# One-core adaLN transformer block with 16-head attention and routed experts: loads reordered at the start, ten fills ahead of the scores, two heads per strip of sums, no ninth projection

## The chip, the cores and the metric

The kernel runs on one core of one Trainium2 chip. The metric is the device time of one execution in microseconds (us), lower is better. Engines are named as in the profile: PE (TensorE, matmuls; PEld its weight loads), DVE (VectorE), ACT (ScalarE), POOL (GpSimd), SP (SyncE, which only issues DMAs here).

## The reference

Eight batches of 512 tokens of 128 channels go through one block. All weights of the four attention projections are binarised (sign times mean magnitude of a row). A modulation of six rows per batch comes from SiLU(c) @ wmod.

```python
h = layernorm(x) * (1 + ca) + sa
q, k, v = binlinear(h, Wq, bq), binlinear(h, Wk, bk), binlinear(h, Wv, bv)   # 16 heads of 8
att = softmax(q @ k.T * 8 ** -0.5)                     # 512 x 512 for each head and batch
x = x + ga * binlinear(att @ v, Wp, bp)
h = layernorm(x) * (1 + cb) + sb
shared = (silu(h @ sg.T) * (h @ su.T)) @ sd.T
w = top-2 of 8 experts by sigmoid(h @ router.T + bias), scores normalised to sum 1
x = x + gb * (shared + sum over the chosen experts of w * expert(h))
```

## The kernel before

Every engine has its own program, written out by hand, and they meet through semaphores. The stages are: a start, a loop of eight batches of attention (unrolled), and the feed-forward part (shared expert, then the routed experts' units), which the change does not touch apart from the normalisation of the last sums.

**Queries and keys.** q and k of a batch are computed in float32 and split into three bfloat16 parts each (`first_part` on DVE, line 336; `split_qk` on DVE for batch 0 and on POOL for all later ones, line 343). SP stores the parts to DRAM (`store_parts`, line 395: three DMAs of 128 KB each for q and for k) and loads them back stacked (`load_stack`, line 418): for each group of four heads three DMAs into `qs` and three into `ks`, so that 72 rows hold all nine products of parts. Two more rows of the stack take the negative row maximum in two parts. For batch 0 ACT stores k and loads the first group's keys (lines 733 to 740).

**Two passes over the scores.** A fill (`max_scores`, line 1285) is two matmuls that write the scores of 256 queries of one head to one of two `mx` banks; DVE reduces it to maxima (`maxima`, line 886). There are 32 fills per batch. Four heads' maxima are transposed (`max_T`), split in two (`split_max`) and spread by SP into the query stack (`spread_max`, units m0 to m3). The second pass (`scores`, line 1297) writes score minus maximum, transposed, to the banks `st`; ACT takes the exponential (line 705); `products` (line 1311) multiplies with v.

**Slots.** A batch has 16 slots of one group of four heads and 128 keys each. In a slot PE issues scores 0 and 1, a fill, whatever unit the slot has (`between`), score 2, a fill, score 3, and the products of the slot before. The fills run two groups ahead: slot n fills for the group eight slots later. Sixteen fills of batch 0 precede the first slot. `AT_SLOT` names the unit of each slot; all units pass through one PSUM bank, `misc`, in the order of this list, and `use` counts them. Projections are made two batches ahead; batch 6 makes those of a ninth batch, whose x is batch 0's.

**Sums.** v carries a column of ones, so `products` gives numerator and denominator. The four heads of a group write four strips of 32 partitions of one bank over four slots; ACT copies the bank out (`evacuate_y`), PE transposes it (`y_T`, four transposes), DVE divides (`normalise_y`), so four times per batch (y0 to y3).

**The queues around it.** In each batch SP issues, in order: the row m1, group 0's stacks of the next batch, x, m2, group 1's stacks, the x after next, m3, group 2's, the store of q two batches on, m0 of the next batch, group 3's, the store of k. POOL scatters a batch's 512 x 2 routed rows (`scatter`, eight indirect DMAs) after that batch's successor has split its q and k, so at the turn to the batch after it.

Of the kernel before, what the change touches and what calls it, by code (L numbers as in the profile page):

```python
# [11 lines left out]
P = 128  # L12
B, T, C = 8, 512, 128
H = 16
# [4 lines left out]
SLOTS = G * TT  # L19
E, I = 8, 256  # L20
# [21 lines left out]
def adaln_block(nc: bass.Bass, x, Wq, bq, Wk, bk, Wv, bv, Wp, bp, sh_gate, sh_up, sh_down,  # L42
                gate_w, up_w, down_w, router_w, routing_bias, c, wmod, out):
    ctx = ExitStack()
    with ctx:
# [6 lines left out]
        def sem(name):  # L52
# [44 lines left out]
        y_rden = sb("y_rden", [P, TT, HG])  # L97
# [83 lines left out]
        q_dram = [nc.dram_tensor(f"q_parts{i}", (DH, PARTS, H, T), BF16).ap() for i in range(2)]  # L181
# [4 lines left out]
        k_dram = [nc.dram_tensor(f"k_parts{i}", (PARTS, DH, H, T), BF16).ap() for i in range(2)]  # L186
# [4 lines left out]
        c_loaded = sem("c_loaded")  # L191
        consts_ready = sem("consts_ready")
# [90 lines left out]
        OF_BEFORE = ("y3", "yT", "out", "h2T", "lg", "rank")  # L283
        OF_AFTER = ("v", "ln1", "q", "k", "m0")
        FIRST = [u for n, slot in enumerate(AT_SLOT) for u in slot + ["rows"] * (n == 3) if u not in OF_BEFORE]
        LAST = [u for u in STEADY if u not in OF_AFTER]
# [14 lines left out]
        def use(b, what):  # L301

            if b.const == -1:
                return BEFORE.index(what)
            if b.const == 0:
                return len(BEFORE) + FIRST.index(what)
            steady = len(BEFORE) + len(FIRST) + (b.n - 1) * len(STEADY)
            return steady + (LAST if b.const == B - 1 else STEADY).index(what)

        ROW_DMAS = 16 * M_PARTS  # L310
# [21 lines left out]
        def group_ahead(b, g):  # L332

            return (b, g + 2) if g + 2 < G else (b.plus(1), g + 2 - G)

        def first_part(dve, b, i, done):

            if b.const > 0:
                dve.wait_ge((q_stored, k_stored)[i], 48 * b.n)
# [14 lines left out]

        two_ones = 1.0 + 0x3F80 * 2.0 ** -23
# [5 lines left out]
        def fill_values(eng, i):  # L361
# [3 lines left out]
            eng.memset(vs[i][:, :, :, DH], 1.0).then_inc(v_ready[i], 1)  # L365
# [10 lines left out]
        def _(sp):  # L376
            for i, w in enumerate((Wq, Wk, Wv, Wp)):
                sp.dma_start(w_nat[:, i, :], w).then_inc(w_loaded, 16)
            sp.dma_start(x_in[:], x[0].rearrange("(t p) c -> p t c", p=P)).then_inc(x_in_loaded, 16)
            sp.dma_start(c_nat[:], c).then_inc(c_loaded, 16)  # L380
# [3 lines left out]
            sp.dma_start(router_nat[:], router_w).then_inc(c_loaded, 16)  # L384
# [5 lines left out]
            def load_x(b):  # L390

                sp.wait_ge(ln1_ready, TT * b.n)
                sp.dma_start(x_in[:], x[bass.ds(b.n % B, 1)].rearrange("o (t p) c -> p (o t) c", p=P)).then_inc(x_in_loaded, 16)

            def store_parts(b, i):
# [5 lines left out]
                dram, stored = ((q_dram[b.par].rearrange("d i h t -> i d h t"), q_stored), (k_dram[b.par], k_stored))[i]  # L401
                for j in range(PARTS):
                    sp.dma_start(dram[j].rearrange("d h t -> h d t"), qk_parts[i][:, j, :]).then_inc(stored, 16)

            def load_q_stack(b, g):
# [5 lines left out]
                sp.wait_ge(q_stored, 48 * (b.n + 1))  # L411
                for j in range(PARTS):
                    r = j * PARTS * DH
                    sp.dma_start(qs[b.par][r:r + PARTS * DH, HG * g:HG * (g + 1), :],
                                 q_dram[b.par].rearrange("d i h t -> (d i) h t")[:, HG * g:HG * (g + 1), :]
                                 ).then_inc(stack_loaded[b.par][g], 16)

            def load_stack(b, g):

                load_q_stack(b, g)  # L420
                sp.wait_ge(k_stored, 48 * (b.n + 1))
                for i in range(PARTS):
                    sp.dma_start(ks[b.par][i:PROD:PARTS, HG * g:HG * (g + 1), :],
# [1130 lines left out]
```

## Time and profile before

| | us |
|---|---|
| median of 3 runs | 778.0 |
| lowest and highest of them | 775.58 and 785.37 |
| profiled execution, its own time | 778.23 |
| span of the profiled execution | 776.5 |
| TensorE granted clock, mean over the span | 0.938 |

PE is busy for 650.0 us of the span, DVE for 527.3, ACT for 419.7, POOL for 275.9. A matmul's end is modelled in the profile and matmuls overlap, so a busy PE is not one at its peak. Busy shares are averages over stages of different kinds; what a change in one stage is worth is read from that stage. The chain of waits follows the last instruction back to what released it, step by step. The busy times by stretch are cut here at the start of the first score matmul of a slot, so a row is the time of whole slots.

### The profile page before, as it was taken

Reading aid. Unit: us, or ns where it says so; the run is one execution under the profiler, and the core shown is the slowest. Engines: PE = TensorE matmul, PEld = TensorE weight load, DVE = VectorE, ACT = ScalarE, POOL = GpSimd, SP = SyncE. Lnnn points to the kernel's source line nnn. Section 1 sums busy time; section 2 is a strip of 40 time slices with the busy share of each in tenths; the row PEclk is TensorE's granted clock in tenths of the full one; section 3 lists DMA queues with packets and bytes.
Section 4 is the critical chain, followed back from the end, with each engine's and each line's share of the span. In section 5 each row is a group of like instructions: output and inputs, shape, how many; then the busy total and the mean of one; then the engine's idle time right before and its main releaser. Section 6 shows DMA issues by size and latency. Waiting matters only on the chain.

```text
span 776.5 us, 13264 instructions
## 1 busy us (share of the span) xinstructions
PE 650.0 (84%) x3722; PEld 309.3 (40%) x3723; DVE 527.3 (68%) x1206; ACT 419.7 (54%) x857; POOL 275.9 (36%) x322
## 2 busy tenths in 40 slices
PE   3479999997998999799899799979998988897820
PEld 1213333332332333233233233223465977776720
DVE  5396888985886888588588678854468644444427
ACT  2115777764775686576467558748632444433320
POOL 6030032405225143241422514333334445545445
PEclk9977999998999899899799979989999999999975
DMA  2412131222223142222223313212302222222239
GB/s 85 142 54 65 46 103 54 74 77 79 59 78 94 44 104 66 58 72 67 80 58 88 84 33 89 58 31 90 104 7 67 71 58 64 63 65 62 65 88 246
DMA packets 62628, 58.13 MB, mean 75 GB/s; under 512 B 10437, under 2 KB 55655, under 8 KB 62576
## 3 DMA queue, kind: packets, MB, share of 16 engines
q1 hardware_dynamic: 57540, 47.95, 22.5%
q0 software_dynamic: 4352, 8.47, 3.4%
q10 hardware_dynamic: 684, 1.08, 0.4%
q8 instruction: 25, 0.41, 0.2%
q14 instruction: 27, 0.22, 0.1%
HBM read 38.95 MB, written 18.77 MB: 74 GB/s over the span
## 4 chain that ended last, share of the span: by engine, by line
PE 59%; DVE 19%; issue 7%; ACT 6%; DMA 3%; another core or an unknown queue 2%; SPq 1%; ACTq 1%; DVEq 0%; POOL 0%; POOLq 0%
PE pv L1319 12%; PE st L1308 11%; PE mx L1293 10%; PE st L1486 10%; DVE neg_max L891 9%; ACT pt L705 4%; PE misc L1198 3%; PE mx L1423 2%; PE pv L1495 2%; PE misc L1495 2%; PE misc L1227 1%; DVE ln L867 1%; PE st L1433 1%; DVE x L1190 1%
## 5 line engine op out<-in xcount | busy, mean ns | idle before, releaser
L891 DVE TENSOR_REDUCE neg_max<-mx 128x2 f32<-128x1024 f32 x256 | 306.3, 1216 | 102.7 <-PE mx L1293 76.2
L705 ACT ACTIVATE pt<-st 128x512 f32<-128x512 f32 x496 | 282.4, 598 | 160.2 <-PE st L1308 122.2
L1308 PE MATMUL st<-qs,ks 74*128 74x512 bf16 x496 | 177.9, 401 | 29.5 <-issue 20.7
L1293 PE MATMUL mx<-ks,qs 72*128 72x512 bf16 x512 | 164.7, 405 | 20.4 <-DVE neg_max L891 13.1
L1319 PE MATMUL pv<-pt,vs 128*32 128x512 f32 x1024 | 144.0, 636 | 0.4 <-ACT pt L705 0.4
L1308 PEld LDWEIGHTS st<-qs,ks 74*128 74x128 bf16 x496 | 40.9, 100 | 170.8 <-ACT pt L705 98.6
L650 POOL DMA_INDIRECT results<-qs,home_u x72 | 71.9, 999 | 83.9 <-ACT qs L818 64.9
L1486 PE MATMUL st<-vs 128*128 128x128 f32 x576 | 78.3, 279 | 19.0 <-DVE vs L1142 13.0
L1293 PEld LDWEIGHTS mx<-ks,qs 72*128 72x128 bf16 x512 | 48.9, 102 | 88.8 <-DVE neg_max L891 32.5
L1486 PEld LDWEIGHTS st<-vs 128*128 128x128 f32 x576 | 70.0, 192 | 23.5 <-ACT vs L805 14.0
L611 POOL DMA_INDIRECT routed<-rec,row_u x64 | 63.5, 993 | 43.8 <-DVE row_u L970 25.7
L349 POOL TENSOR_TENSOR qk_r<-qk_f,qk_parts 128x512 f32<-128x512 f32 x16 | 18.6, 1163 | 151.5 <-DVE qk_parts L341 151.4
L1142 DVE TENSOR_TENSOR vs<-vs,st 128x256 f32<-128x256 f32 x72 | 30.0, 417 | 60.5 <-ACT vs L811 57.1
L811 ACT ACTIVATE vs<-st 128x256 f32<-128x256 f32 x72 | 27.8, 387 | 71.0 <-PE st L1486 58.8
L1319 PEld LDWEIGHTS pv<-pt,vs 128*32 128x32 f32 x1024 | 20.5, 110 | 55.3 <-issue 39.6
L1154 DVE COPY vs<-qs 128x512 f32 x72 | 32.3, 450 | 14.9 <-issue 9.6
L577 POOL TENSOR_SCALAR ve<-mv 128x4 f32<-128x4 f32 x17 | 3.8, 225 | 100.8 <-DVE mv L862 85.0
L595 POOL TENSOR_TENSOR ln<-ln,mod_now 128x512 f32<-128x512 f32 x8 | 10.1, 1268 | 60.7 <-DVE ln L867 60.7
L1423 PE MATMUL mx<-h2T,shared_w 128*128 128x512 f32 x64 | 29.9, 600 | 1.9 <-DVE pt L1044 1.9
L1495 PE MATMUL pv<-ks,vs 128*128 x144 | 23.8, 288 | 3.0 <-ACT qs L818 2.2
L1227 PE MATMUL misc<-hT,wT 128*128 128x512 f32 x36 | 22.4, 709 | 3.6 <-ACT hT L682 2.9
L710 ACT ACTIVATE y_strips<-pv 128x512 f32<-128x512 f32 x32 | 19.1, 597 | 11.1 <-PE pv L1319 11.0
(174 smaller groups left out, 720.4 us busy)
## 6 DMA issues: line engine op xcount, KB each, us to landing
qs<-q_parts SPq DMA_DIRECT2D x96, 96.0 KB
ks<-k_parts SPq DMA_DIRECT2D x93, 96.0 KB
ks<-routed SPq DMA_DIRECT2D x72, 65.0 KB
q_parts<-qk_parts SPq DMA_DIRECT2D x27, 128.0 KB, 2.4
k_parts<-qk_parts SPq DMA_DIRECT2D x24, 128.0 KB
x_in<-L_attn_x SPq DMA_DIRECT2D x10, 256.0 KB, 3.0
x_ep<-L_attn_x SPq DMA_DIRECT2D x8, 256.0 KB, 2.9
qs<-results SPq DMA_DIRECT2D x8, 256.0 KB, 4.7
```

The source lines that it names most:

```text
L611: pool.indirect_dma_start(out=routed_dram, out_offset=bass.IndirectOffsetOnAxis(ap=row_u[:, k, t:t + 1], axis=0), in_=rec[b.par][:, k, t, ...
L650: pool.indirect_dma_start(out=result_dram, out_offset=bass.IndirectOffsetOnAxis(ap=home_u[:, slot:slot + 1], axis=0), in_=y_u[slot], in_of ...
L705: act.activation(pt[n % 2][:, hh, :], score_bank(b, n, hh), ACT.Exp, scale=SCALE).then_inc(exp_done, 1)
L891: dve.tensor_reduce(neg_max[g % 2][:, hh, 2 * half:2 * half + 2], mx_bank[half][:], AX_X, ALU.max, negate=True).then_inc(mx_free, 1)
L1154: dve.tensor_copy(w_unit[slot % WRING], gate_up[:].rearrange("p e i -> p (e i)")[:, bass.ds(first, 2 * I)]).then_inc(w_ready, 1)
L1227: pe.matmul(misc[:], wT[:, i, :], hT[:], start=True, stop=True).then_inc(misc_full, 1)
L1293: last = pe.matmul(mx_bank[half][:, t, :], qs[b.par][0:PROD, h, q0:q0 + P], ks[b.par][0:PROD, h, :], start=True, stop=True)
L1308: pe.matmul(score_bank(b, n, hh), ks[b.par][0:STACK, h, j * P:(j + 1) * P], qs[b.par][0:STACK, h, :], start=True, stop=True).then_inc(st_f ...
L1319: last = pe.matmul(pv_bank[32 * hh:32 * (hh + 1), :], vs[b.par][:, j, HG * g + hh, :], pt[n % 2][:, hh, :], start=(j == 0), stop=(j == TT ...
L1423: last = pe.matmul(mx_bank[j][:, which, :], shared_w[:, IC * which + j, :], h2T[:, T * b:T * (b + 1)], start=True, stop=True)
L1486: last = pe.matmul(st_bank[slot % 2][:, m * P:(m + 1) * P], w_unit[slot % WRING][:, m * P:(m + 1) * P], xuT[slot % 2], start=True, stop=True)
L1495: last = pe.matmul((pv_bank, misc)[slot % 2][:, 0:C], act_u[slot % WRING][:, j * P:(j + 1) * P], down[:].rearrange("p e j c -> p (e j c)") ...
```

## The change

At the start, x is issued first and c, the router and wmod go on ACT's queue. c's transposes, SiLU and the first modulation rows come ahead of the weights' transposes; the statistics of batch 0 come ahead of the weights' signs; the memset of the keys' ones moves behind the first normalisation. The parts of q and k of batch 0 are stored for the first head group alone, its stacks are loaded, and then the rest is stored. k's parts are stored with one DMA in a layout of head, channel, part, token; the roles of q and k in the order of the stacked rows are exchanged, so that key rows are loaded in pieces of one head (1 KB) and query rows in pieces of four heads (4 KB), with a step of three partitions.

Ten fills precede the first slot in place of sixteen, and slots 0 to 5 of batch 0 take three fills each (one, then two). A fill's wait for its group's stacks stands at the group's first fill instead of the head of the slot.

v's columns are laid out so that the even group of a pair of groups has its 9 columns first and the odd group the next 9, with zeros elsewhere; two groups then accumulate into the same strips over eight slots, and evacuation, transposes and division run twice per batch (y0, y1). v is evacuated by two activations.

Batch 6 makes no ninth batch's projections, and the loads, splits and stores that belonged to them go.

```diff
+YG = 2
+Y_SLOTS = SLOTS // YG
+V_STEP = DH + 1
...
-        BEFORE = ["wT", "c", "mod", "ln1_0", "q_0", "k_0", "v_0", "ln1_1", "q_1", "k_1", "shared1", "shared2", "m0"]
+        BEFORE = ["c", "mod", "wT", "ln1_0", "q_0", "k_0", "v_0", "ln1_1", "q_1", "k_1", "shared1", "shared2", "m0"]
...
-        AT_SLOT = [["v"], ["m1"], ["y3"], ["yT"], ["out"], ["m2"], ["y0"], ["ln1"], ["q"], ["m3"], ["h2T"], ["y1"],
-                   ["lg", "m0"], ["y2"], ["k"], ["rank"]]
+        AT_SLOT = [["v"], ["m1"], ["y1"], ["yT"], ["out"], ["m2"], [], ["ln1"], ["q"], ["m3"], ["h2T"], ["y0"],
+                   ["lg", "m0"], [], ["k"], ["rank"]]
...
+        FIRST_FILLS, CATCH_UP = 10, 6
+        def fills_at(b, n):
+            if b.const == 0 and n < CATCH_UP:
+                f = FIRST_FILLS + 3 * n
+                return [f], [f + 1, f + 2]
+            f = 2 * (SLOTS * b.n + n + SLOTS // 2)
+            return ([f], [f + 1]) if f < 2 * SLOTS * B else ([], [])
+        def m_slots(first):
+            return (2, 5, 9) if first else (1, 5, 9)
...
+        def value_rows(i, r):
+            return vs[i][:].rearrange("p t (y r s) e -> p (t y) r s e", y=YG, r=2)[:, :, r, :, V_STEP * r:V_STEP * (r + 1)]
...
         def _(sp):
+            sp.dma_start(x_in[:], x[0].rearrange("(t p) c -> p t c", p=P)).then_inc(x_in_loaded, 16)
             for i, w in enumerate((Wq, Wk, Wv, Wp)):
                 sp.dma_start(w_nat[:, i, :], w).then_inc(w_loaded, 16)
-            sp.dma_start(x_in[:], x[0].rearrange("(t p) c -> p t c", p=P)).then_inc(x_in_loaded, 16)
-            sp.dma_start(c_nat[:], c).then_inc(c_loaded, 16)
...
-                dram, stored = ((q_dram[b.par].rearrange("d i h t -> i d h t"), q_stored), (k_dram[b.par], k_stored))[i]
-                for j in range(PARTS):
-                    sp.dma_start(dram[j].rearrange("d h t -> h d t"), qk_parts[i][:, j, :]).then_inc(stored, 16)
+                if i == 0:
+                    for j in range(PARTS):
+                        sp.dma_start(q_dram[b.par][j].rearrange("d h t -> h d t"), qk_parts[0][:, j, :]).then_inc(q_stored, 16)
+                else:
+                    sp.dma_start(k_dram[b.par].rearrange("h d i t -> (h d) i t"), qk_parts[1][:]).then_inc(k_stored, 16)
...
                 for j in range(PARTS):
                     r = j * PARTS * DH
+                    sp.dma_start(ks[b.par][r:r + PARTS * DH, HG * g:HG * (g + 1), :],
+                                 k_dram[b.par].rearrange("h d i t -> (d i) h t")[:, HG * g:HG * (g + 1), :]
...
             load_x(B1)
-            store_parts(B0, 0)
+            sp.wait_ge(parts_ready, 1)
+            store_q_heads(0, HG)
+            sp.wait_ge(q_stored, 16 * PARTS)
             load_q_stack(B0, 0)
+            store_q_heads(HG, H)
...
         def _(act):
-            act.dma_start(wmod_sb[:], wmod).then_inc(c_loaded, 16)
+            act.dma_start(c_nat[:], c).then_inc(c_loaded, 16)
+            act.dma_start(router_nat[:], router_w).then_inc(c_loaded, 16)
+            act.dma_start(wmod_sb[:], wmod).then_inc(wmod_loaded, 16)
...
-                act.activation(vs[b.par][:, :, :, 0:DH], misc[:].rearrange("p (t h d) -> p t h d", t=TT, d=DH),
-                               ACT.Copy).then_inc(misc_free, 1)
+                v = misc[:].rearrange("p (t r s d) -> p t r s d", r=2, s=HG, d=DH)
+                act.activation(value_rows(b.par, 0)[:, :, :, 0:DH], v[:, :, 0], ACT.Copy)
+                act.activation(value_rows(b.par, 1)[:, :, :, 0:DH], v[:, :, 1], ACT.Copy).then_inc(misc_free, 1)
...
-            for j in range(PARTS):
-                act.dma_start(k_dram[0][j].rearrange("d h t -> h d t"), qk_parts[1][:, j, :]).then_inc(k_stored, 16)
+            act.dma_start(k_dram[0][0:HG].rearrange("h d i t -> (h d) i t"), qk_parts[1][0:HG * DH]).then_inc(k_stored, 16)
...
+            act.dma_start(k_dram[0][HG:H].rearrange("h d i t -> (h d) i t"), qk_parts[1][HG * DH:P]).then_inc(k_stored, 16)
...
-                dve.reciprocal(y_rden[:], y[:, :, :, DH]).then_inc(rden_ready, 1)
+                dve.reciprocal(y_rden[:], y[:, :, :, DH:DH + V_STEP + 1:V_STEP]).then_inc(rden_ready, 1)
...
-            stats1(B0)
             layer_norm1(B0)
+            fill_keys(dve, 0)
             stats1(B1)
...
-            for hh in range(HG):
-                maxima(B0, 0, hh)
-            maxima(B0, 1, 0, (0,))
+            maxima(range(FIRST_FILLS - 1))
             split_max(B0, 0, use(AHEAD, "m0"))
-            maxima(B0, 1, 0, (1,))
-            for i, w in enumerate("qk"):
-                first_part(dve, B1, i, use(AHEAD, w + "_1"))
-            for hh in range(1, HG):
-                maxima(B0, 1, hh)
+            maxima(range(FIRST_FILLS - 1, FIRST_FILLS))
...
-                if j == 0 and (b.const > 0 or g > 0):
-                    pe.wait_ge(y_evacuated, G * b.n + g)
+                if n % Y_SLOTS == 0 and (b.const > 0 or g > 0):
+                    pe.wait_ge(y_evacuated, YG * b.n + g // 2)
                 for hh in range(HG):
                     last = pe.matmul(pv_bank[32 * hh:32 * (hh + 1), :], vs[b.par][:, j, HG * g + hh, :], pt[n % 2][:, hh, :],
-                                     start=(j == 0), stop=(j == TT - 1))
+                                     start=(n % Y_SLOTS == 0), stop=(n % Y_SLOTS == Y_SLOTS - 1))
...
-                    if n == 5 and not last:
+                    if n == 5 and b.const < B - 2:
                         layer_norm1(b.plus(2))
```

## Rows read from the trace of the kernel before

**Rows 1.** The page: its head, and the chain that ended last, by engine.
```profile
span 776.5 us, 13264 instructions
...
PE 59%; DVE 19%; issue 7%; ACT 6%; DMA 3%; another core or an unknown queue 2%; SPq 1%; ACTq 1%; DVEq 0%; POOL 0%; POOLq 0%
```

**Rows 2.** Chain of waits, 0 to 70 us: start us, us, what.
```profile
2.17 3.42 DMA w_nat<-L_attn_Wp
...
9.88 0.61 ACT wT L668
...
14.01 1.13 PE misc L1198 x4
...
24.06 0.70 DVE qk_parts L353
...
26.11 4.05 DMA k_parts<-qk_parts
...
32.60 4.11 DMA ks<-k_parts
...
36.76 1.89 PE mx L1293 x4
...
49.76 0.04 DVE m_rows L902
```

**Rows 3.** Stretch: length, then busy PE, PEld, DVE, ACT, POOL; clock; DMA; GB/s.
```profile
57.34:68.09 10.75, 10.75 (x34) 4.40 (x33) 7.56 (x16) 5.05 (x9) 1.41 (x3) 0.50 0.20 53
68.09:82.09 14.00, 13.50 (x71) 3.36 (x68) 10.62 (x16) 10.05 (x18) 0.69 (x1) 0.98 0.21 62
96.17:99.28 3.11, 3.01 (x21) 0.78 (x17) 2.99 (x3) 2.27 (x4) 0.00 (x0) 1.00 0.06 11
...
327.24:334.46 7.22, 6.70 (x42) 2.10 (x38) 7.15 (x18) 5.04 (x9) 1.27 (x2) 1.00 0.28 81
334.46:351.28 16.82, 16.63 (x99) 6.08 (x95) 14.42 (x20) 13.91 (x25) 9.14 (x11) 1.00 0.29 81
351.28:366.62 15.34, 14.24 (x88) 5.15 (x85) 13.21 (x36) 10.30 (x19) 0.40 (x1) 1.00 0.23 66
468.74:472.44 3.70, 3.70 (x23) 1.24 (x19) 3.43 (x4) 2.96 (x6) 3.50 (x3) 1.00 0.03 10
```

**Rows 4.** The same view: slots 2, 3 of batch 4, most of batch 7's.
```profile
309.19:323.51 14.32, 9.63 (x44) 3.15 (x41) 6.84 (x13) 4.85 (x9) 5.56 (x7) 0.76 0.24 66
...
505.00:512.00 7.00, 3.96 (x25) 1.54 (x22) 3.00 (x4) 1.84 (x4) 4.33 (x5) 1.00 0.16 49
```

**Rows 5.** Timeline of the start: start us, us, engine, line, operation, tiles.
```profile
1.69 3.47 DVE L359 MEMSET ks<- 32x4096 f32 x1 [1.56 <-PEq L1545]
...
50.06 1.22 SPq L448 DMA_DIRECT2D qs<-m_rows  x2
```

**Rows 6.** DMA issues: tiles, queue, count, KB each, median us to landing.
```profile
q_parts<-qk_parts SPq DMA_DIRECT2D x27, 128.0 KB, 2.4
...
qs<-m_rows SPq DMA_DIRECT2D x64, 4.0 KB, 1.7
```

**Rows 7.** Groups by line, whole span: busy us, mean ns; idle before, releasers.
```profile
L891 DVE TENSOR_REDUCE neg_max<-mx 128x2 f32<-128x1024 f32 x256 | 306.3, 1216 | 102.7 <-PE mx L1293 76.2 <-remote 18.9 <-issue 4.4
...
L811 ACT ACTIVATE vs<-st 128x256 f32<-128x256 f32 x72 | 27.8, 387 | 71.0 <-PE st L1486 58.8 <-issue 7.4 <-remote 4.7
...
L710 ACT ACTIVATE y_strips<-pv 128x512 f32<-128x512 f32 x32 | 19.1, 597 | 11.1 <-PE pv L1319 11.0
...
L867 DVE TENSOR_SCALAR ln<-x_in,mv,rstd 128x128 f32<-128x128 f32 x36 | 9.9, 330 | 1.6 <-POOL rstd L579 1.6
...
L910 DVE TENSOR_TENSOR y_tok<-misc,y_rden 128x128 f32<-128x128 f32 x32 | 9.3, 291 | 1.1
...
L908 DVE RECIPROCAL y_rden<-misc 128x16 f32<-128x16 f32 x32 | 7.9, 246 | 12.4 <-PE misc L1198 8.0 <-remote 4.4
L341 DVE CAST qk_parts<-qk_f 128x512 bf16<-128x512 f32 x18 | 7.8, 438 | 2.5 <-ACT qk_f L690 2.5
```

More of the change, by code:

```diff
@@ L185, in adaln_block @@
         gb_dram = nc.dram_tensor("gb_rows", (B, C), F32).ap()
[L186 removed]
+        k_dram = [nc.dram_tensor(f"k_parts{i}", (H, DH, PARTS, T), BF16).ap() for i in range(2)]
         w_loaded = sem("w_loaded")
@@ L759, in body @@
                         act.activation(mod_rows.rearrange("p k c -> p (k c)"), misc[0:B, :], ACT.Copy).then_inc(misc_free, 1)
-                    if n == 8 and not last:
+                    if n == 8 and b.const < B - 2:
                         evacuate_qk(b.plus(2), 0, use(b, "q"))
@@ L763, in body @@
                         evacuate_yT(use(b, "yT"))
-                    if n == 7 and not last:
+                    if n == 7 and b.const < B - 2:
                         project_in(b.plus(2), use(b, "ln1"))
@@ L884, in layer_norm2, with maxima @@
                 normalise(x1_tile(b), mv2, rstd2, rstd2_ready, ln2, ln2_ready, b)
-            def maxima(b, g, hh, halves=(0, 1)):
-                for half in halves:
-                    fill = 2 * HG * (G * b.n + g) + 2 * hh + half
-                    dve.wait_ge(mx_full, fill + 1)
+            def maxima(fills):
+                for f in fills:
+                    b, g, hh, half = fill_of(f)
+                    dve.wait_ge(mx_full, f + 1)
                     dve.tensor_reduce(neg_max[g % 2][:, hh, 2 * half:2 * half + 2], mx_bank[half][:], AX_X, ALU.max,
@@ L1032, in body @@
                         (likeliest, choose)[n - 13](b.plus(-1))
-                    if n < 8 or not last:
-                        maxima(*group_ahead(b, n // TT), n % TT, (1,))
+                    maxima(fills[1])
                     if n == 12 and not last:
@@ L1217, in _ @@
             last.then_inc(misc_full, 1)
+            free(use(AHEAD, "wT"))
+            pe.wait_ge(setup_dve, 7)
+            transposes(lambda i: w_nat[:, i, :]).then_inc(misc_full, 1)
             def ln1_T(b, done):
@@ L1288, in max_scores @@
                 fill = 2 * HG * (G * b.n + g) + 2 * hh + half
+                if hh == 0 and half == 0:
+                    pe.wait_ge(stack_loaded[b.par][g], STACK_DMAS * (b.half + 1))
                 if b.const > 0 or g > 0 or hh > 0:
@@ L1342, in modulation_rows @@
                 pe.matmul(misc[0:B, :], silu_T[:], wmod_sb[:, 2 * C:6 * C], start=True, stop=True).then_inc(misc_full, 1)
-            for fill in range(2 * 2 * HG):
-                g, hh, half = fill // (2 * HG), fill // 2 % HG, fill % 2
-                if fill % (2 * HG) == 0:
-                    pe.wait_ge(stack_loaded[0][g], STACK_DMAS)
-                max_scores(B0, g, hh, half)
+            for fill in range(FIRST_FILLS):
+                max_scores(*fill_of(fill))
                 if fill == 1:
```

198 lines of the change are left out of this document (107 added, 91 removed).

## Prediction

> **What bounds the kernel now.** I read the page first. The span is 776.5 us inside an execution of 778.23 us, so 1.7 us lie around it, and that execution stands 0.2 us over the median of 778.0. The chain that ended last goes 59% through TensorE and 19% through VectorE [rows 1], so neither engine alone is the bound. I therefore read by stage. The kernel has three: a start until the first score matmul at 57.34 us, eight attention batches of 16 slots, and the feed-forward part, which the change leaves alone.
>
> The chain of waits over the start [rows 2] is one thread. The reader is to see three links in it. The weights land at 5.59 and their transposes leave ScalarE at 10.49; only then come c, its SiLU and the modulation, and the transposes of the first normalised batch begin at 14.01. The last part of the first keys is ready at 24.76, but their store lands at 30.16 and their reload lets the first fill of maxima begin at 36.76: 12.0 us for one trip to memory and back. Then nine maxima run, the split of the first row of maxima has its last step at 49.76, and seven more fills follow before the first scores.
>
> The busy times by stretch, cut where the first score matmul of a slot starts, tell the batches apart [rows 3]. In batch 4 slots 5 and 6 are VectorE's (7.15 of 7.22 us), slots 7 to 11 TensorE's (16.63 of 16.82), slots 12 to 15 mostly VectorE's again (13.21 of 15.34, with 36 short instructions and the gaps between them). A slot with nothing beside its scores, fills and products takes 3.11. Slots 2 and 3 of batch 4 take 14.32, twice the 7 that two such slots take in batch 0 at full clock, with TensorE busy for only 9.63 [rows 4]: a stall of some 7 us while GpSimd's scatter runs (5.56 busy), in each batch from 2 to 7, six in all.
>
> **The change part by part.** *c, x, and the weights behind them.* Off the thread goes the stretch from 10.49 to 14.01, 3.5 us, since c, SiLU and modulation now run while the weights load. Added is x ahead of the weights; the fourth weight was issued at 2.17 and landed 3.42 later, one issue more is about 0.5, and a 256 KB transfer ahead of them in the queue could make it 1.0. I take 0.7: everything up to the keys is 2.8 us earlier, the keys ready at 21.96. The statistics moved ahead of the weights end before these land and cost nothing; were x late they would hold the weights up by that much, at most the 3.42 that one transfer took here. The 3.47 us memset [rows 5] moves from before the weights to behind the first normalisation; VectorE waits there anyway for the transposes (1.13 [rows 2]), two evacuations of ScalarE (0.6 each [rows 7]) and the projection between them; without that cover it would cost its 3.47, and were the projection free, 1.2.
>
> *The first head group alone.* Before, three stores of 128 KB took from 24.79 to 30.16, 5.4 us; now one of 96 KB does. One undisturbed 128 KB store lands in a median of 2.4 [rows 6]. Bounds 2.4 and 5.4; I take 2.5, since little else is in flight, so 24.5. By the Trainium skill (DMA: Bandwidth & Descriptors, "Anatomy of one DMA — SWDGE (gpsimd) path") a DMA costs about 2.0 us fixed plus its bytes at 436 GB/s, so cutting bytes alone would save little: an estimate from that page is 1.4 us saved instead of 2.9 and a sum of 763.5 instead of 762. The 4.05 us of the third store against the median of 2.4 [rows 2, 6] speak for queueing, which the change does remove. The reload took 6.6 (30.16 to 36.76). It stays three DMAs; their bytes are the same, in rows of 1 KB instead of 4. Lower bound 3.6 (a landing of 2.4 [rows 6] behind two issues of 0.6 [rows 5]), upper 6.6; I take 5.1, as the second group's loads are now issued later. The first fill then starts at 29.6, 7.2 earlier. The rest of the first batch's heads is stored behind it: on SP's queue ahead of the loads of groups 1 to 3, and ahead of the row of maxima; that store lands at about 29, eighteen loads at some 0.6 an issue [rows 5] take 11, so SP is through at about 40, and each us later than 43 would delay the scores by one.
>
> *Ten fills ahead.* From the first fill to the end of the split takes 13.3 as before (36.76 to the issue of the row at 50.06), so 42.9; the row's two small DMAs land 2.3 later (0.6 for the first issue [rows 5], 1.7 to landing [rows 6]). First scores at 45.2 instead of 57.34: 12.1 us. Six fills move into slots 0 to 5. Those slots took 24.75 (10.75 and 14.00) with VectorE busy 18.2 [rows 3]. Six maxima at 1.216 add 7.3 and two casts at 0.438, once ahead of the scores, 0.9 [rows 7]: 26.4. At 7.15 of 7.22 busy that is 26.7, at 13.21 of 15.34 it is 30.7. I take 29.3, 4.55 more. What the six fills cost TensorE (12 matmuls at 0.22, half of the half-clock spacing of the four at 36.76) lies under that. Net 7.55 earlier. The wait for a group's load moves from the head of a slot to its first fill; loads land ahead of it in both places, so nothing.
>
> *Two heads per strip.* Per batch two evacuations on ScalarE (0.597), eight transposes and two reciprocals (0.246) go; four multiplies of 0.291 stay [rows 7], two of them moved from slots 6 and 13 into 2 and 11. So VectorE loses 0.54 in slot 6 and 0.54 in slot 13, inside the two stretches where it is the bound, and gains 0.29 in slots 2 and 11, where TensorE or the stall covers it (14.42 busy of 16.82 [rows 3]); without cover only 0.49 a batch would be left. ScalarE's evacuation of v becomes two of 256 elements, 2 x 0.387 for 0.597, plus 0.18 in slot 0, seven times. Net 0.9 in batches 1 to 6; in batch 0 only slot 6 is tight and slot 13 gives a little, 0.7; in batch 7, without fills, ScalarE is close and I take 0.9. Together 7.0. Bounds: 2.5 (8 times 0.49 less 0.18) and 13 (8 times 1.6, were the two evacuations worth half of theirs on top).
>
> *No ninth batch.* Batch 6 loses a normalisation, two projections, their evacuations, casts, splits and six stores. Slot 8 falls from 3.70 to the bare 3.11, 0.6; slots 5 and 6 lose four normalising instructions of 0.33 and stop at the bare pair, 0.45; slot 7 0.15; slots 12 to 15 a cast of 0.44 [rows 3, 7]. 1.7, with bounds 1.0 and 3.3. GpSimd's splits and SP's stores were hidden and give nothing.
>
> The sum is 7.55 + 7.0 + 1.7 = 16.25 from 778.23: **762.0 us**.
>
> **The rivals.** *The earlier scores are given back at half clock.* Slots 0 and 1 ran at the half rate of 1.2 GHz (0.50 granted), 5.4 us each, and the rate came back about 11 us after the scores began [rows 3]. After the change TensorE idles from fill nine until the row has landed, some 2.5 us, and then carries three fills a slot, 6.3 at half rate. If the rate comes back after the same 11 us, my 29.3 holds. If it stays at 1.2 GHz throughout, the six slots take 37.8, 13 more than before, the start gives nothing, and the time is 770. For it: that idle stretch, and the half rate that the old first slots began with. Against it: from the first score on nothing in those slots left it idle (10.75 of 10.75). The Trainium skill (TensorE: Matmul & The Clock Gate, Part 1) has it that the throttled state is the default and activity releases it, which is this rival's mechanism; the 0.50 of the first slots agrees.
>
> *Slower: the keys in four times as many rows lengthen the stall.* The loads of the next batch's first group fall into the stretch where the scatter holds TensorE up. Key loads of 288 rows in place of 72 per group could stretch it. It takes 3.25 us in each of the five batches from 2 to 6 to eat the whole gain, and doubling the 7 us gives 762 + 35 = 797. Against it: the last batch loads no stacks and still has TensorE at 3.96 of 7.00 in the same slots [rows 4], so the scatter alone makes the stall.
>
> *The strips buy nothing* because another wait ends at the same point in slots 6 and 13: only 2.5 of the 7.0, 766.5.
>
> *More than I count:* the DMA trip at its lower bounds, the half rate gone sooner, ScalarE's freed 1.2 us a batch also felt: about 752.
>
> **How the numbers follow.** Forecast 0.53, its own range 757 to 767 (2.5 us either way in the start and the slots behind it, 2.5 in the strips); half clock 0.17; strips nothing 0.08; more 0.15; slower 0.07. Cutting about 0.05 below and 0.13 above gives 752 to 771. Two per cent, about what a measurement of this kernel can tell from no change, is 762.4 here, so the forecast is cut nearly in half: faster by over 2% is 0.15 and some 0.31 of the 0.53; slower takes the doubled stall, 0.03; within is the rest.
>
> **What would show it.** The start is right if the first fill lies at 28.5 to 31 and the first score at 44 to 47. The slots behind it are right if slot 6 of batch 0 begins at 73 to 76 instead of 82.09; if the granted clock is 0.50 in all of them, the first rival has it. The strips are right if the stretches of batch 4 that took 7.22 and 15.34 take about 6.7 and 14.8, and slots 7 to 11 stay at 16.8. The ninth batch is right if slot 8 of batch 6 takes 3.1. Slots 2 and 3 of batches 2 to 7 should stay near 14; at 17 the slower rival is true.

## The result, and the profile after

The changed kernel takes 761.7 us (median of 10 runs, 757.8 to 767.0) where the kernel before took 780.3 beside it: a ratio of 0.9768, interval 0.9729 to 0.9806. It is clearly faster; whether by more than 2% the interval leaves open. Forecast: 762.0, a gain of 16.25 from 778.23; by these medians the gain is 18.7. The sum came out; two of its terms did not, as the runs below show. The profiled execution has a span of 758.6 us against 776.5. The page's head and its chain by engine, against [rows 1]:

```profile
span 758.6 us, 13020 instructions
...
PE 62%; DVE 17%; issue 9%; ACT 5%; SPq 3%; DMA 3%; DVEq 0%; POOL 0%; ACTq 0%; POOLq 0%
```

The chain of waits over the start, against [rows 2] (start us, us, what):

```profile
2.79 3.75 DMA w_nat<-L_attn_Wp
...
10.88 0.61 ACT wT L724
11.53 1.13 PE misc L1246 x4
...
24.91 4.23 DMA ks<-k_parts
29.19 1.89 PE mx L1344 x4
...
43.01 0.29 DVE m_rows L951
44.28 1.69 DMA qs<-m_rows
46.02 1.03 PE st L1359 x2
```

The reader sees the modulation gone from between the weights and the first transposes (10.49 to 14.01 before, 11.49 to 11.53 now), the first fill at 29.19 instead of 36.76, and the first score at 46.02 instead of 57.34.

The busy times by stretch, cut as in [rows 3, 4]: slots 0 to 5 of batch 0, its slot 6, then slots 2 and 3, 5 and 6, 7 to 11, 12 to 15 of batch 4, and slot 8 of batch 6. Columns: stretch, its length, busy us of PE, PEld, DVE, ACT and POOL, granted clock, DMA share, GB/s.

```profile
46.02:74.45 28.43, 26.16 (x113) 8.00 (x113) 24.41 (x40) 14.69 (x27) 7.18 (x8) 0.97 0.20 59
74.45:79.83 5.38, 5.38 (x20) 1.18 (x16) 3.93 (x4) 2.28 (x4) 0.00 (x0) 0.51 0.50 148
300.95:314.51 13.56, 9.71 (x45) 3.31 (x41) 7.37 (x13) 5.14 (x9) 5.46 (x7) 0.78 0.25 70
318.60:325.82 7.22, 6.46 (x37) 1.64 (x34) 7.19 (x16) 4.55 (x8) 1.26 (x2) 1.00 0.20 57
325.82:342.76 16.94, 16.75 (x99) 6.04 (x96) 13.96 (x21) 13.91 (x25) 9.15 (x11) 1.00 0.33 88
342.76:357.61 14.85, 13.95 (x85) 4.69 (x82) 13.05 (x34) 9.80 (x18) 0.41 (x1) 1.00 0.25 72
456.59:459.75 3.16, 3.06 (x20) 0.78 (x17) 3.16 (x4) 2.27 (x4) 2.78 (x3) 1.00 0.08 22
```

Slots 12 to 15 of batch 4 lost 0.49 of their 15.34 and slot 8 of batch 6 is bare, close to the forecast. Slots 5 and 6 take 7.22 as before, though y0's turn and normalise are gone from slot 6. Slot 6 of batch 0 runs at half rate (0.51, at 1.2 GHz). And slots 2 to 4, where the scatter stalls TensorE, take 103.7 us together in batches 2 to 7 against 107.9: 4.2 us that no term of the sum holds.

By the starts of the slots, the 17.9 us of span divide so: first score 11.3 earlier, batch 0 then 5.0 longer, slots 2 to 4 of batches 2 to 7 4.2 shorter, the other slots of batches 1 to 7 5.8 shorter, and the feed-forward part behind batch 7 1.6 shorter, 223.1 against 224.7. What had to be settled was whether the 4.2 and the 1.6 belong to the change, and what the strips, the fills and the lone head group were worth each.

### The profile page after: what moved, and what is told of

It reads as the page before. It is cut to its first block, busy times and chain, and to the rows that moved or that the text cites. A ratio compares the mean times of both kernels' runs of the same rounds, so it can differ in the third digit from the quotient of the medians.

```text
span 758.6 us, 13020 instructions
## 1 busy us (share of the span) xinstructions
PE 647.0 (85%) x3650; PEld 302.3 (40%) x3651; DVE 521.8 (69%) x1176; ACT 409.3 (54%) x845; POOL 269.3 (36%) x316
## 2 busy tenths in 40 slices
DMA packets 65332, 56.81 MB, mean 75 GB/s; under 512 B 10069, under 2 KB 59639, under 8 KB 65280
## 4 chain that ended last, share of the span: by engine, by line
PE 62%; DVE 17%; issue 9%; ACT 5%; SPq 3%; DMA 3%; DVEq 0%; POOL 0%; ACTq 0%; POOLq 0%
PE pv L1370 13%; PE st L1359 13%; PE mx L1344 12%; DVE neg_max L942 8%; PE st L1529 7%; ACT pt L755 3%; PE misc L1246 3%; PE mx L1466 3%; PE pv L1538 2%; PE misc L1538 2%; PE misc L1276 2%; PE misc L1282 1%; SPq L558 1%; PE st L1476 1%; SPq L562 1%
## 5 line engine op out<-in xcount | busy, mean ns | idle before, releaser
L377 POOL TENSOR_TENSOR qk_r<-qk_f,qk_parts 128x512 f32<-128x512 f32 x14 | 16.3, 1163 | 130.3 <-DVE qk_parts L369 130.1
L1370 PEld LDWEIGHTS pv<-pt,vs 128*32 128x32 f32 x1024 | 20.5, 109 | 55.9 <-issue 39.5
L834 ACT ACTIVATE pt<-mx 128x512 f32<-128x512 f32 x16 | 9.6, 597 | 28.0 <-PE mx L1466 15.4
L1538 PE MATMUL misc<-ks,vs 128*128 x144 | 23.4, 285 | 1.3 <-ACT qs L869 0.8
```

Source lines behind the costliest of these rows:

```text
L1370: last = pe.matmul(pv_bank[32 * hh:32 * (hh + 1), :], vs[b.par][:, j, HG * g + hh, :], pt[n % 2][:, hh, :], start=(n % Y_SLOTS == 0), stop ...
L1538: last = pe.matmul((pv_bank, misc)[slot % 2][:, 0:C], act_u[slot % WRING][:, j * P:(j + 1) * P], down[:].rearrange("p e j c -> p (e j c)") ...
```

## The experiments

"End of batch 7" is a point 1.0 us behind the end of its last score matmul, in every kernel alike. The strongest run comes first, since the others stand on it.

**The scatter paced.** GpSimd sends a batch's eight indirect transfers back to back, from slot 0 of the second batch after it; here they are sent apart, over slots 1 to 6, 11 and 12 of that batch. In a pair, the first number is the transfer and the second the number of that batch's slots whose products it waits for.

```
+                pieces(b, [(0, 1)])
                 if b.const < B - 2:
                     rstd(mv1, ve1, var1_ready, rstd1, rstd1_ready, stats1_ready, b.plus(2))
+                pieces(b, [(1, 2), (2, 3), (3, 4)])
...
+                pieces(b, [(4, 5), (5, 6)])
...
                     split_qk(pool, b.plus(2), 0)
+                pieces(b, [(6, 11), (7, 12)])
...
-                if not first:
-                    scatter(b.plus(-1))
```

> The changed kernel, but GpSimd's eight scatter transfers of a batch no longer go out back to back between slots 0 and 4: one goes out in each of slots 1 to 6, and two in slots 11 and 12. Theory A (eight in a row hold back TensorE's completions, one alone is absorbed by the two banks): slots 2 to 4 of batches 2 to 7, 103.7 us together in the changed kernel where 6 x 10.9 = 65 us would be undisturbed, come to 65 to 75, the half clock behind them goes too, and the time falls from 761.7 to about 730 (720 to 740). Theory B (each transfer costs TensorE the same wherever it stands): the loss of some 38 us is spread over the slots and the time stays at 757 to 767. Theory C (something else in slots 2 to 4 holds it back): those slots stay at 100 to 106 us and so does the time.

717.6 us, 0.9249 of the kernel before (0.921 to 0.9288): theory A, and beyond its range of 720 to 740, since the slots came down further than I had them (62.3 for 65 to 75). One transfer at a time costs nothing that shows: batch 1, which has none, takes 56.81 us, and batches 2, 3 and 5, with eight, 56.85. A version of either kernel with all scatters behind batch 7 gave no time: with the records of all batches kept, a tensor of 16 KB a partition finds only 9 KB of SBUF left. GpSimd's timeline, first the changed kernel, then the paced one (start us, us, engine, line, operation; idle before and its releaser):

```profile
296.42 1.12 POOL L658 DMA_INDIRECT routed<-rec,row_u  x1 [0.17 <-issue]
297.84 0.96 POOL L658 DMA_INDIRECT routed<-rec,row_u  x1 [0.30 <-issue]
...
305.41 0.96 POOL L658 DMA_INDIRECT routed<-rec,row_u  x1 [0.30 <-issue]
```

```profile
285.75 1.01 POOL L667 DMA_INDIRECT routed<-rec,row_u  x1 [5.08 <-PE pv L1392]
...
289.19 1.10 POOL L667 DMA_INDIRECT routed<-rec,row_u  x1 [1.03 <-PE pv L1392]
```

The paced kernel by stretch: slots 0 to 5 and 6 of batch 0; slots 2 and 3, 5 and 6, 12 to 15 of batch 4; slots 5 and 6 of batch 6.

```profile
45.66:73.61 27.95, 25.68 (x112) 8.07 (x113) 23.68 (x40) 14.69 (x27) 7.20 (x8) 1.00 0.21 60
73.61:77.63 4.02, 3.18 (x21) 0.69 (x17) 4.02 (x4) 2.28 (x4) 0.00 (x0) 1.00 0.29 83
285.38:292.08 6.70, 6.70 (x44) 2.56 (x41) 6.67 (x13) 4.85 (x9) 3.39 (x4) 1.00 0.37 112
295.81:303.08 7.27, 6.46 (x38) 1.64 (x34) 7.24 (x16) 4.55 (x8) 3.34 (x4) 1.00 0.29 77
320.01:334.86 14.85, 13.94 (x84) 4.68 (x81) 13.06 (x34) 9.80 (x18) 2.44 (x3) 1.00 0.26 80
409.46:416.00 6.54, 6.29 (x37) 1.64 (x34) 6.38 (x12) 4.55 (x8) 3.34 (x4) 1.00 0.26 72
```

Slots 2 and 3 of batch 4 fall from 13.56 us to 6.70 with TensorE busy throughout at full clock, and the half clock behind the stall (0.78 on average in those slots) is gone with it. Batches 1 to 5 now repeat each other within 0.15 us (56.81 to 56.96), so small terms can be read off.

**The kernel before, paced alike.** The same edit in the kernel before: the change without the stall.

> The kernel before with the paced scatter (one transfer in each of slots 1 to 6, two in slots 11 and 12 of the next batch). With the stalls gone from both kernels its difference to the paced changed kernel (717.6 us) is the price of the change by itself. Theory A (the terms that the trace of the changed kernel shows: start to the end of batch 0 some 7, strips and ninth batch 5.8, tail 1.6, and the 4.2 us in slots 2 to 4 were the scatter stall): 14 to 15 us, a time of 732. Theory B (the 4.2 us belong to the change itself): 18 to 19, 736. Theory C (the prediction's terms as they stood, 16.25): 734. The slots tell A from B: by A slots 2 to 4 of batches 2 to 7 take 10.5 us in this kernel, as in batch 1 of the kernel before; by B 11.1.

730.8 us, 0.9448 (0.942 to 0.9475), so the change is worth 13.2 us by the medians; by the difference of the two ratios it is 0.0199, or some 15.5 us with some 3.7 either way. Between the profiled executions the end of batch 7 moves from 506.17 to 492.74: 13.4. Slots 0 to 5 of batch 0, and slots 2 and 3, 5 and 6, 12 to 15 of batch 4 in this kernel:

```profile
57.68:81.17 23.49, 22.42 (x101) 7.53 (x99) 18.10 (x31) 15.10 (x27) 2.10 (x3) 0.85 0.21 61
294.70:301.48 6.78, 6.72 (x45) 2.57 (x41) 6.61 (x13) 4.86 (x9) 3.38 (x4) 1.00 0.35 110
305.21:312.48 7.27, 6.69 (x42) 2.10 (x38) 7.20 (x18) 5.04 (x9) 3.34 (x4) 1.00 0.34 98
329.31:344.65 15.34, 14.24 (x89) 5.15 (x86) 13.21 (x36) 10.30 (x19) 2.44 (x3) 1.00 0.26 76
```

Slots 2 to 4 of batch 4 take 10.51 us here and 10.44 in the paced changed kernel, and in batches 2 to 7 together 62.8 and 62.3. So at most 0.5 of the 4.2 us is work taken from them; the rest is a smaller stall, theory A. The 13.4 divide into the start (first score 57.68 to 45.66, 12.0 earlier), batch 0 4.45 longer, 2.7 in batches 1 to 5, 2.1 in batch 6 and 1.1 in batch 7. The feed-forward part took 217.8 us in this execution and 222.0 in the other, and the change leaves it alone: over all the profiled kernels it lies between 217.8 and 224.7, and the 1.6 of the main comparison lie within that.

**Four strips again.** In the paced changed kernel each head group has its own strip, turn, normalise and evacuation, and v one activation, as before.

```
-YG = 2
+YG = 4
...
-                    if n == 11:
-                        normalise_y(b, 0, use(b, "y0"))
+                    if n in (6, 11, 13):
+                        g = (6, 11, 13).index(n)
+                        normalise_y(b, g, use(b, f"y{g}"))
```

> The paced changed kernel with the strips undone: four strips of one head group each, with a turn, a normalise and an evacuation for each, as before the change. The prediction's term is 7.0 us (0.9 in each full batch: 0.54 in slots 5 and 6, 0.54 in slots 12 to 15, 0.18 lost in slot 0), so 724.6; the trace of the changed kernel says 0.49 in slots 12 to 15 and nothing in slots 5 and 6, 0.5 per batch, some 4 us, so 721.6. If strips buy nothing, 717.6.

721.1 us, 0.9318 (0.9291 to 0.9346). Its batch 4, slots 5 and 6 and slots 12 to 15:

```profile
298.89:306.15 7.26, 6.68 (x41) 2.10 (x37) 7.19 (x18) 5.04 (x9) 3.34 (x4) 1.00 0.25 74
...
322.98:338.31 15.33, 14.24 (x88) 5.15 (x85) 13.20 (x36) 10.30 (x19) 2.43 (x3) 1.00 0.27 76
```

The slots say 0.48 in slots 12 to 15 and nothing in slots 5 and 6, so 0.48 in each of batches 2, 3 and 5. Batch 1 is longer by 0.97, 0.34 of it in slot 5, batch 7 by 1.07, most of it in slot 13, batch 0 by 0.62. The end of batch 7 moves by 6.4; 0.5 of this is the start and 0.8 a stretch at half clock in batch 6 of this execution, which leaves some 5 us for the strips. The times agree with that no better than they can: 3.5 by the medians, 5.3 with 3.7 either way by the ratios.

**The normalise behind the maxima.** A test of why slots 5 and 6 didn't move.

```
-                    if n == 5 and b.const < B - 2:
-                        layer_norm1(b.plus(2))
...
                     maxima(fills[1])
+                    if n == 5 and b.const < B - 2:
+                        layer_norm1(b.plus(2))
```

> The paced changed kernel, with the first layer normalise of two batches on (four VectorE instructions in slot 5) placed behind that slot's second maxima in place of ahead of them. Theory A (the prediction's reading, that VectorE's work in slots 5 and 6 sets their length, missed that TensorE's fill in slot 6 waits for the maxima at the end of slot 5, which stand behind the normalise; the room that the strips freed is there but behind the wait): slots 5 and 6, 7.27 us together in batches 1 to 5, come to 6.5 to 6.8, and the time from 717.6 to 714 or 715. Theory B (the wait moves to the next maxima, in slot 6): 7.1 to 7.3 and no change.

712.7 us, 0.9219 (0.916 to 0.9277), a little below its 714 to 715, and slots 5 and 6 fall from 7.27 to 6.54: theory A. The end of batch 7 moves by 3.4, which is 0.7 in each of five batches. VectorE in slots 5 and 6 of batch 4, and one row of TensorE, in the paced kernel:

```profile
298.99 1.15 DVE L928 TENSOR_SCALAR ln<-x_in,mv,rstd 128x128 f32<-128x128 f32 x4
300.06 3.47 DVE L964 TENSOR_REDUCE neg_max<-mx 128x2 f32<-128x1024 f32 x3
...
301.33 0.61 PE L1366 MATMUL mx<-ks,qs 72*128 72x512 bf16 x2 [0.56 <-DVE neg_max L964]
```

and the same timeline of VectorE with the normalise moved:

```profile
297.05 1.20 DVE L964 TENSOR_REDUCE neg_max<-mx 128x2 f32<-128x1024 f32 x1
298.18 1.09 DVE L928 TENSOR_SCALAR ln<-x_in,mv,rstd 128x128 f32<-128x128 f32 x4
```

TensorE's second fill of slot 6 needs the bank that the second maxima of slot 5 read. Those stood behind four normalising instructions. With y0's turn and normalise still in slot 6, in the paced kernel before, the same fill waits for the same maxima, and y0's division starts only behind it (TensorE, then VectorE):

```profile
310.73 0.60 PE L1315 MATMUL mx<-ks,qs 72*128 72x512 bf16 x2 [0.39 <-DVE neg_max L913]
311.73 0.23 DVE L930 RECIPROCAL y_rden<-misc 128x16 f32<-128x16 f32 x1
```

VectorE is busy for 7.20 of 7.27 us with y0's normalise and 7.24 without: what it lost there it filled with maxima that run earlier, and the slots grew no shorter. The cost lay in the order of its queue, not in the amount.

**Sixteen fills, and thirteen.** In `FIRST_FILLS, CATCH_UP = 10, 6` the pair becomes 16, 0 or 13, 3. The first run of thirteen is on the changed kernel as it is, the other two on the paced one.

> The changed kernel with thirteen fills ahead of the scores in place of ten, so that three slots catch up in place of six. Predicted working (a fill ahead costs about what a third fill of a slot costs): first score 46.0 + 3 x 1.2 = 49.6, slots 3 to 5 back to 3.9, 3.1 and 3.7 us from 4.33, 3.97 and 5.58, so batch 0 ends 0.4 us later to 0.5 earlier. If slot 6's half clock (72.94 to 79.77 us) goes with the third fills, another 1.6 us go: batch 0 ends at 107.5 to 108 instead of 109.6, and the time is 759 to 761. Neither can be told by the time alone; the end of batch 0 tells it.

> The paced changed kernel with all sixteen fills ahead of the scores, as before the change. By the prediction's working ten fills bring the first score forward by 4.9 us and cost 4.55 in slots 0 to 5, so here the first score is at about 50.5 and the end of batch 0 within 1 us of 107.4: 717 to 718.5. Thirteen fills ended batch 0 at 104.7 and 105.3, since three fills ran while the first maxima's rows were under way; if that is the reason, three more fills take 1.2 us each in the open and win nothing in the slots, and batch 0 ends at 108 to 109.

> The paced changed kernel with thirteen fills ahead of the scores, in place of ten. With the burst of scatters still in, thirteen fills had the first score at 45.3 us and the end of batch 0 at 104.7, against 45.7 and 107.4 in the paced kernel with ten. Theory A (the three fills run while the first maxima's rows are on their way, and three slots of batch 0 lose a third fill): the end of batch 0 at 104.5 to 105.5 and 715 us. Theory B (that run had an early start by a better clock at 33 to 40 us): first score at 46.7 to 49, end of batch 0 at 106 to 108, 717 to 718 us.

| kernel | us, ratio to before | first score | batch 0 | ends |
|---|---|---|---|---|
| paced, 10 fills | 717.6, 0.9249 (0.921 to 0.9288) | 45.66 | 61.73 | 107.39 |
| paced, 16 | 716.8, 0.928 (0.9224 to 0.9336) | 48.96 | 58.18 | 107.14 |
| paced, 13 | 715.2, 0.926 (0.922 to 0.9299) | 46.81 | 58.54 | 105.34 |
| changed, 10 | 761.7, 0.9768 (0.9729 to 0.9806) | 46.02 | 63.58 | 109.60 |
| changed, 13 | 760.5, 0.9815 (0.9764 to 0.9866) | 45.30 | 59.42 | 104.72 |

The times can't tell these apart; the ends of batch 0 can, as far as the clock is alike. Ten fills and sixteen end batch 0 within 0.25 us of each other: 3.3 won ahead and 3.55 paid behind. The gain at the first score was smaller than the working's 4.9, and my expectation that sixteen would end batch 0 at 108 to 109 was wrong. The clock is not alike here: with sixteen, fills between 33.9 and 39.9 ran at full rate (0.60 us for a pair, 1.06 with ten), but the half rate behind them lasted until 60.5 instead of 52.6. So the 0.25 shows only that little is left of the net.

Thirteen win 2.1 us on the paced kernel, where both executions have half rate until 52.6 or 52.7: the end of batch 0 is theory A's. The first score, at 46.81, is theory B's: the 45.30 of the unpaced run came with fills at full rate between 33.5 and 39.5. For that run I had expected the first score at 49.6 and the end of batch 0 at 107.5 at the earliest; 45.30 and 104.72 are both well ahead, in part because the three fills had been priced with nothing to cover them. TensorE ahead of the first score, with ten fills in the changed kernel and with thirteen:

```profile
42.55 0.42 PE L1289 MATMUL misc<-ident,neg_max 128*16 128x128 f32 x1
46.02 1.03 PE L1359 MATMUL st<-qs,ks 74*128 74x512 bf16 x2 [3.05 <-DMA qs<-m_rows]
```

```profile
40.80 0.42 PE L1289 MATMUL misc<-ident,neg_max 128*16 128x128 f32 x1
41.11 1.04 PE L1344 MATMUL mx<-ks,qs 72*128 72x512 bf16 x2
43.04 2.17 PE L1344 MATMUL mx<-ks,qs 72*128 72x512 bf16 x4 [0.90 <-DVE neg_max L942]
45.30 1.03 PE L1359 MATMUL st<-qs,ks 74*128 74x512 bf16 x2
```

With ten, TensorE waits 3.05 us for the row of maxima to come back from its trip; three fills fit under it but for some 1.2 us (46.81 for 45.66).

**The first batch stored whole.** One store of each q part and one of k for all heads, in place of the first head group ahead of the rest.

```
-            store_q_heads(0, HG)
+            store_q_heads(0, H)
...
-            store_q_heads(HG, H)
...
-            act.dma_start(k_dram[0][0:HG].rearrange("h d i t -> (h d) i t"), qk_parts[1][0:HG * DH]).then_inc(k_stored, 16)
+            act.dma_start(k_dram[0].rearrange("h d i t -> (h d) i t"), qk_parts[1][:]).then_inc(k_stored, 16)
```

> The paced changed kernel, with the first batch's q and k parts stored for all sixteen heads at once, in place of the first head group ahead of the rest. By the prediction's working of the start 2.8 of the 7.2 us by which the first fill comes earlier are the order of the loads, and 4.4 the head group alone: first fill at 33.6 us, first score at 50, time 722. Rival, from the rows of the changed kernel (its small k store has landed before ScalarE comes to the loads at 24.1 us): only the longer landing counts, about 2 us: first fill at 31.2, first score at 48, time 719.6.

720.4 us, 0.932 (0.9265 to 0.9374); first score at 47.33, end of batch 0 at 109.12, 1.7 later than paced. The chain of waits:

```profile
22.11 2.33 DMA k_parts<-qk_parts
...
25.65 5.65 DMA ks<-k_parts
31.34 1.89 PE mx L1364 x4
```

The first fill is at 31.34, 2.5 later than the 28.86 of the paced kernel; the rival has the times. It had them for the store, but the last of the three loads of keys goes out 0.8 later here (25.65 for 24.85) and takes 5.65 where it took 3.96: 1.7 of the 2.5 are the load's.

**The key parts in the layout of before.** Rows of 4 KB, and three stores where the change has one; the first head group still alone; scatter in a burst.

```
-                    sp.dma_start(k_dram[b.par].rearrange("h d i t -> (h d) i t"), qk_parts[1][:]).then_inc(k_stored, 16)
+                    for j in range(PARTS):
+                        sp.dma_start(k_dram[b.par][:, j].rearrange("d h t -> h d t"), qk_parts[1][:, j, :]).then_inc(k_stored, 16)
```

> The changed kernel, scatter in a burst, with the key parts in the layout of the kernel before (rows of all sixteen heads, three stores of a batch, loads in 4 KB rows in place of 1 KB). If the key rows bear on the scatter stall, slots 2 to 4 of batches 2 to 7 move from 103.7 us: by the prediction's rival (rows of 1 KB lengthen it) down by some us, and if the shorter stall of the changed kernel came from these rows, up to 107 or 108. If the layout has no part in it, 102 to 105 and a time of 760 to 763, with the start of batch 0 within 1 us of 46.0.

759.3 us, 0.9795 (0.9756 to 0.9835). The last store of the first head group's keys and what follows it:

```profile
23.59 3.00 DMA k_parts<-qk_parts
...
27.43 3.22 DMA ks<-k_parts
30.70 1.89 PE mx L1347 x4
```

Slots 2 to 4 take 106.9 us. Against the same batches without a burst, batches 2 to 7 are 44.7 us longer in the kernel before and 44.1 here, both with 4 KB key rows; 40.5 and 41.5 in the changed kernel and with thirteen fills, both with 1 KB rows. That speaks for the rows having shortened the stall by some 3 us, against the rival that they lengthen it; it is one execution of each, and the times don't resolve it.

**Bursts of four, and of two.** The eight transfers as two bursts of four (slots 1 and 11), then as four pairs (slots 1, 3, 5, 11); the edit of the fours:

```
-                pieces(b, [(0, 1)])
+                pieces(b, [(0, 1), (1, None), (2, None), (3, None)])
...
-                pieces(b, [(6, 11), (7, 12)])
+                pieces(b, [(4, 11), (5, None), (6, None), (7, None)])
```

> The changed kernel with the eight scatter transfers of a batch in two bursts of four back to back, from slot 1 and from slot 11 of the next batch. Theory A (TensorE is held back only once more than some four or five transfers are under way at once: in the burst of eight its completions come late from about 6 us after the first issue): slots 2 to 4 of batches 2 to 7 take 62 to 66 us, slots 11 to 14 stay as they are, and the time is 717 to 721. Theory B (the loss grows with the transfers in a burst): each burst costs half of a full one, 3 us and a stretch of half clock, and the time is 735 to 760.

> The changed kernel with the eight scatter transfers of a batch in four pairs (slots 1, 3, 5 and 11). One at a time cost nothing that can be seen, four in a row some 8 us over the kernel, eight in a row 43. If what counts is how many are under way at once, two are still free: slots 1 to 6 and 11 to 13 as with single ones, 717 to 719 us. If every transfer behind the first of a burst costs the same, pairs cost 4/6 of what two bursts of four do (four second transfers against six later ones): some 5 us, 722 to 723.

Fours: 725.7 us, 0.9368 (0.9308 to 0.9429). Pairs: 720.0, 0.9256 (0.921 to 0.9303). Batches 2 to 7 are 8.5 us longer than with single transfers for fours, and within 0.1 each for pairs; the end of batch 0 of that execution was 2.5 us late, ahead of any scatter. With bursts of four, slots 2 and 3 of batch 4 and then its slots 12 to 15:

```profile
288.92:296.08 7.16, 6.94 (x44) 2.59 (x41) 5.46 (x12) 4.21 (x8) 5.18 (x6) 1.00 0.44 123
...
324.32:340.65 16.33, 13.94 (x85) 4.69 (x81) 13.05 (x34) 9.70 (x18) 4.40 (x5) 1.00 0.28 81
```

Slots 2 to 4 kept within theory A's bounds (65.1 us), but slots 13 to 15 lost too, though not in every batch (16.33 here, 14.85 in batches 3 and 5), so neither theory of that run holds as put: one and two in a row are free, two bursts of four cost 1.4 us a batch, one of eight about 7.

**Together.** The paced changed kernel with thirteen fills and the normalise moved.

> What paid, together: the paced changed kernel with thirteen fills ahead of the scores and the first normalise behind slot 5's second maxima. In the profiled executions the fills brought batch 0's end from 107.4 to 105.3 us and the normalise took 0.7 from each of five batches, 3.4 in all, at places that don't touch. If they add up: 717.6 - 2.1 - 3.4 = 712, end of batch 7 at 487.3 in place of 492.8. If the catch-up slots of batch 0 and the moved normalise get into each other's way, 714 or more.

712.0 us, 0.915 (0.9113 to 0.9186), end of batch 7 at 487.1: they add up. It is the fastest version found by its median, if not clear of the moved normalise alone, and some 50 us below the changed kernel, 44 of them the scatter's.

## Why the prediction was right in its sum and wrong in two terms

**The order of the loads** held: keys ready at 21.96 by the working; the k store went out at 22.29. No run undoes this order alone, so its worth is read from the trace.

**The first head group alone**: the first fill came at 29.19 for 29.6. I gave the 2.9 us saved on the store to the lone head group, with less queueing as the reason. The queueing is right, but it is the single store for k that ends it: one store of all heads, 384 KB, landed in 2.33 (the run stored whole), and three of 32 KB each had landed only at 26.59, 4.4 us after the first was issued (the run in the layout of before, whose rows are shorter too). Nor was the store what the loads waited for: ScalarE issued them at 24.13, behind its evacuation of the next batch's transposes, with the 96 KB landed by then. The reload took 5.06 for 5.1. The Trainium skill (DMA: Bandwidth & Descriptors, "Anatomy of one DMA — SWDGE (gpsimd) path") has a fixed 2.0 us outweigh the bytes at this size; by its figures 384 KB would take about 2.9, an estimate from that page. The 2.33 here, on ScalarE's queue, lie below it. The prediction's 1.4 us does not come out of that page's figures: 288 KB less make some 0.7, an estimate too. The lone group is worth 2.5 at the first fill, 1.7 of them in the load, and 1.7 at the end of batch 0.

**Ten fills ahead**: first score 45.2 forecast, 46.02 and 45.66 measured; slots 0 to 5 at 29.3, measured 28.43 and 27.95. The working's net of 0.35 for the fills alone measured 0.25 the other way, with the clock unlike: nothing either way. It left a gap of 3 us unread as room: the idle stretch of 2.5 us that it named for the clock was the place for three more fills.

**Half clock throughout** did not come, but the column that shows it, 0.97 and 1.00 for slots 0 to 5, is too good. The profile's clock has no entry ahead of 52.46 us in the changed kernel and 52.59 in the paced one, and shows 1.00 there; the matmuls tell the rate. Score matmuls of the paced kernel up to 52 us, then from 53 on (least, median and longest ns):

```profile
L1381 PE MATMUL st<-qs,ks x5: 606/634/634, 45.7 to 51.6; 74*128 74x512 bf16 x5
L1381 PE MATMUL st<-qs,ks x18: 379/380/390, 53.1 to 71.4; 74*128 74x512 bf16 x18
```

So the scores began at half rate, and full rate came back 6.4 and 6.9 us later, where the forecast's 29.3 took the 11 of before: the half rate went sooner, one of the conditions under "More than I count". Then slot 6 ran at 0.51 and took 5.38 where it takes 4.02 at full clock in the paced kernel, which no term held. TensorE had carried three fills a slot until then, busy for 26.16 of 28.43 us. It is no fixed cost, but a frequent one: between 72 and 81 us the granted clock is 0.62 to 0.82 in six of the eight profiled kernels with ten fills, and 1.00 in all four with thirteen or sixteen. That is one execution of each.

**Two heads per strip**, 7.0 forecast, some 5 measured: the first term that failed. The step was "VectorE loses 0.54 in slot 6 ... inside the two stretches where it is the bound". A busy share of 7.15 in 7.22 was read as a bound; the wait that sets slot 6 ends ahead of y0's normalise in VectorE's queue. The other half, slots 12 to 15, measured 0.49 for 0.54. ScalarE's two evacuations of v cost 0.07 in slot 1 instead of 0.18 in slot 0.

**No ninth batch**, 1.7 forecast, 1.6 measured: in the paced changed kernel batch 6 takes 55.26 us for 56.85.

**The scatter's stall**, put at no change, is the second term that failed: it shrank by 4.2 us. With the strips 2 short and the start 0.6, the change by itself is 13.4 us between profiled executions, for 16.25. The stall's 4.2, which nothing in the working foresaw, brought the sum back: that 762.0 and 761.7 agree is luck. What else lies between 13.4 and the 18.7 of the medians, the feed-forward part's 1.6 and the clock of batch 0 among it, no run takes apart. **The slower rival** had the mechanism's place right; its sign looks wrong by some 3 us, on one execution of each kernel.

That slots 2 and 3 were a stall of 7 us in six batches stood in the prediction, with the scatter beside it, and was left at that. It was worth 44 us in the changed kernel, more than twice the whole change.

## What to carry to other kernels

A stretch in which an engine is busy throughout is not yet bound by its amount of work: look which instruction in its queue the next engine waits for, and whether what you remove stands ahead of it. Indirect transfers sent in a row can hold up engines that have nothing to do with them; try spreading them over the loop (here two at a time were free) before tuning anything else. And where an engine idles for a small transfer's round trip, count what fits under it before choosing how much to run ahead.

## What the runs showed that was not expected

Eight indirect transfers of 128 rows in a row hold up what waits for TensorE. Its matmuls start on time, but ScalarE gets their results late. In the changed kernel's timeline, TensorE starts the third score matmul of slot 2 of batch 4 at 302.27, and ScalarE can take it up only at 306.63; the profile names no engine for this wait (remote):

```profile
301.44 1.08 ACT L755 ACTIVATE pt<-st 128x512 f32<-128x512 f32 x2 [0.78 <-issue]
306.63 0.60 ACT L755 ACTIVATE pt<-st 128x512 f32<-128x512 f32 x1 [4.10 <-remote]
```

Slots 2 and 3 then cost twice their time, at a mean clock of 0.78. A matmul's end is modelled in the profile, so it can't tell a late matmul from a late signal. One or two transfers in a row cost nothing, two bursts of four 1.4 us a batch on average, one of eight about 7. Which resource they share wasn't found: no run separated descriptors, bytes and completions from each other. With the stall gone, the clock stays at 1.00 in all the stretches of batches 4 and 6 shown for the paced kernel.
